# Mamba and FFN layers on one core: the FFN's down product from two f16 halves to f32, with another order of its tiles

**Profiler page.** One profiled execution on the slowest core, in us unless ns is written; L12 is line 12 of the kernel. 1 busy time (PEld: TensorE's weight loads), 2 busy tenths in 40 slices (PEclk: granted clock), 3 DMA queues, 4 the chain that ended last, 5 costly groups with the idle time before them and its releaser, 6 DMA issues. The chain is left out here.

```text
span 1079.6 us, 15264 instructions
## 1 busy us (share of the span) xinstructions
PE 764.5 (71%) x4328; PEld 543.1 (50%) x4328; DVE 854.6 (79%) x1673; ACT 471.4 (44%) x1145; POOL 685.7 (64%) x473
## 2 busy tenths in 40 slices
PE   3887798562677776417676858867768765878798
PEld 2555675351545454315454536546546434555475
DVE  6983538979989797999898989957889799994233
ACT  4443653452655433437544444436744334441121
POOL 2430108846789978557898989951779797992000
PEclk9998698876589898856999979987889896998899
DMA  9982300120101133101012421002010341003100
GB/s 304 323 261 84 114 7 1 40 59 20 41 0 40 39 105 109 59 0 41 1 39 76 131 67 37 3 20 98 2 40 0 98 117 40 1 1 98 39 1 19
DMA packets 40861, 69.52 MB, mean 64 GB/s; under 512 B 4032, under 2 KB 18624, under 8 KB 40800
## 3 DMA queue, kind: packets, MB, share of 16 engines
q1 hardware_dynamic: 40800, 68.82, 20.1%
HBM read 66.58 MB, written 2.23 MB: 64 GB/s over the span
## 5 line engine op out<-in xcount | busy, mean ns | idle before, releaser
L372 POOL TENSOR_TENSOR scanbuf<-u,scanbuf 128x1024 f32<-128x1024 f32 x128 | 302.6, 2365 | 44.6 <-DVE u L1047 44.6
L1151 PE MATMUL gu<-xT_f,wg 128*128 128x256 f16 x1344 | 190.4, 299 | 122.3 <-DVE hT_f L895 110.6
L533 ACT ACTIVATE dA<-delta,a_sb 128x256 f32<-128x256 f32 x512 | 216.1, 474 | 81.9 <-DVE st L794 81.6
L381 POOL TENSOR_TENSOR scanbuf<-scanbuf 128x512 f32<-128x512 f32 x128 | 174.2, 1361 | 115.5 <-DVE scanbuf L809 114.6
L1151 PEld LDWEIGHTS gu<-xT_f,wg 128*128 (+1 forms) x1344 | 136.4, 106 | 175.6 <-issue 99.9
L794 DVE TENSOR_TENSOR_SCAN st<-dA,carry,scanbuf 128x256 f32<-128x256 f32 x256 | 177.1, 740 | 8.8 <-ACT dA L533 4.3
L1151 PE MATMUL gu<-xT_f,wu 128*128 128x256 f16 x1344 | 180.9, 289 | 0.0
L809 DVE TENSOR_TENSOR scanbuf<-st,scanbuf 128x512 f32<-128x512 f32 x256 | 172.2, 677 | 1.1
L794 DVE TENSOR_TENSOR_SCAN st<-dA,scanbuf 128x256 f32<-128x256 f32 x256 | 161.9, 681 | 12.0 <-issue 5.1
L388 POOL TENSOR_TENSOR y<-y,scanbuf 128x512 f32<-128x512 f32 x128 | 162.6, 1270 | 11.4 <-POOL scanbuf L381 0.4
L1166 PE MATMUL acc<-wd,hT_f 128*128 (+1 forms) x672 | 160.5, 390 | 6.3 <-DVE hT_f L895 6.3
(11 more groups left out here) (86 smaller groups left out, 844.3 us busy)
## 6 DMA issues: line engine op xcount, KB each, us to landing
stream<-in_wstream SPq DMA_DIRECT2D x96, 256.0 KB, 2.6
scanbuf<-bc_scratch SPq DMA_DIRECT2D x32, 512.0 KB, 4.6
scanbuf<-in_gate_q SPq DMA_DIRECT2D x6, 512.0 KB, 4.8
scanbuf<-in_gate_s SPq DMA_DIRECT2D x6, 512.0 KB, 5.9
scanbuf<-in_up_q SPq DMA_DIRECT2D x6, 512.0 KB, 6.9
scanbuf<-in_up_s SPq DMA_DIRECT2D x6, 512.0 KB, 8.4
y<-in_down_q SPq DMA_DIRECT2D x12, 256.0 KB, 4.0
y<-in_down_s SPq DMA_DIRECT2D x12, 256.0 KB, 5.0
```

The costliest lines, as they stand in the source:

```text
L372: nc.gpsimd.tensor_tensor(wbuf[:, 2 * h:2 * h + 2, :, :], u2[:, c % 2, bass.ds(2 * jj, 2), :].unsqueeze(2).to_broadcast([P, 2, QN, T]), bc ...
L381: nc.gpsimd.tensor_tensor(zbuf[:, h, 0, :, :], zbuf[:, h, 0, :, :], zbuf[:, h, 1, :, :], ALU.add).then_inc(zz_s[h], 1)
L533: ins = nc.scalar.activation(dA[k % 2][:, i, :], tile(delta2[:, c % 2, :, :], j), ACT.Exp, scale=a_sb[:, p, bass.ds(j, 1), a:a + 1].rearra ...
L1151: ins = nc.tensor.matmul(gu[s][:, which, :], w[:, a, k, bass.ds(it * 256 + s * P, P)], xT16[:, b, k, :], start=(k == 0 and a == b), stop=( ...
```

**Starting point.**

| what | value |
| --- | --- |
| time, median of 3 (range) | 1080.92 us (1077.8 to 1081.58) |
| profiled execution: its time / its span | 1081.34 / 1079.6 us |
| mean granted TensorE clock | 0.859 |
| busy: TensorE (PE) | 764.5 us, 71% |
| busy: DVE | 854.6 us, 79% |
| busy: ACT | 471.4 us, 44% |
| busy: POOL | 685.7 us, 64% |
| DVE idle ahead of the update of x (L871), ended by a down matmul | 21.9 us, 8 times |
| DMA, HBM read and written | 66.58 MB, 2.23 MB |

**Task.**

```python
def _L0_ffn_ref(x, gate_q, gate_s, up_q, up_s, down_q, down_s):   # H = 512, I = 1792
    Wg = dequant(gate_q, gate_s)      # q * s, s per group of 128 inputs
    Wu = dequant(up_q, up_s)
    Wd = dequant(down_q, down_s)
    gate_score = jax.nn.silu(jnp.einsum('bsh,ih->bsi', x, Wg))
    intermediate = gate_score * jnp.einsum('bsh,ih->bsi', x, Wu)
    return jnp.einsum('bsi,hi->bsh', intermediate, Wd)

x = x + 0.5 * _L0_ffn_ref(_layernorm(x, axis=-1), ...)
x = x + _L0_attn_ref(_layernorm(x, axis=-1), ...)     # the Mamba layer
x = x + 0.5 * _L0_ffn_ref(_layernorm(x, axis=-1), ...)
```

**Modification.** The down weights are kept as one f32 array, written by DVE's multiply itself, and h as one f32 array in SBUF, written by DVE's second multiply itself. The high and low copies of h (ACT, DVE) and of the down weights (ACT, DVE, POOL) are gone, and each down product is one f32 matmul in place of three f16 ones; gate and up stay as they were. In all FFN stages but the first, TensorE now goes tile by tile: gate and up of tile n, then down of tile n-1. Before the next stage's early transposes it now does down of the last tile but one.

```diff
-        wd = sb("wd", [P, 2, IT, H], F16)
+        wd = sb("wd", [P, IT, H])
...
-        hT = hT_f[:, :].bitcast(F16).rearrange("p (s h t) -> p s h t", s=2, h=2)
+        hT = hT_f[:, :].rearrange("p (s t) -> p s t", s=2)
...
# ACT
-                def h_high(it, s):
...
-                    nc.scalar.activation(hT[:, s, 0, :], gu[s][:, 1, :], ACT.Copy).then_inc(hhi_s, 1)
-
                 def step(it, pas, jj):
                     for s in range(2):
                         tanh(it, s)
                         decay(pas, jj, 2 * s)
                         decay(pas, jj, 2 * s + 1)
-                        h_high(it, s)
...
# DVE
+            def multiply_down(i, half, b):
+                for s in range(2):
+                    dve.wait_ge(stage_s[b][s], half * 32 + 32)
+                    nc.vector.scalar_tensor_tensor(tile(wd[:, :, :], i * 2 + s), stg_q[b][:, s, 0:H], SW, stg_s[b][:, s, 0:H],
+                                                   ALU.mult, ALU.mult).then_inc(prep_mul[s], 1)
...
                 def h_part(it, s):
                     n = IT * f + 2 * it + s
                     dve.wait_ge(a_s, n + 1)
-                    nc.vector.scalar_tensor_tensor(gu[s][:, 1, :], tbuf[:, s, :], 0.5 * SH / (SX * SW) ** 2, gu[s][:, 1, :],
+                    if not (isinstance(it, int) and it == 0):
+                        dve.wait_ge(down_s, (IT - 1) * f + 2 * it + s - 1)
+                    elif f:
+                        dve.wait_ge(acc_s, TT * f)
+                    nc.vector.scalar_tensor_tensor(hT[:, s, :], tbuf[:, s, :], 0.5 * SH / (SX * SW) ** 2, gu[s][:, 1, :],
                                                    ALU.mult, ALU.mult).then_inc(h_s, 1)
-
-                def low_part(it, s):
-                    n = IT * f + 2 * it + s
-                    dve.wait_ge(hhi_s, n + 1)
-                    nc.vector.tensor_tensor(hT[:, s, 1, :], gu[s][:, 1, :], hT[:, s, 0, :], ALU.subtract).then_inc(hlo_s, 1)
...
                     scan(pas, jj, 2 * s + 1)
                     times_c(pas, jj, 2 * s)
-                    low_part(it, s)
                     times_c(pas, jj, 2 * s + 1)
...
# TensorE: gate_up, then down
                     if not first(f, it):
-                        pe.wait_ge(hlo_s, n - 1)
+                        pe.wait_ge(h_s, n - 1)
...
-                    pe.wait_ge(hlo_s, n + 1)
+                    pe.wait_ge(h_s, n + 1)
                     for tt in range(TT):
-                        for a, b in ((0, 0), (0, 1), (1, 0)):
-                            ins = nc.tensor.matmul(acc[tt][:, :], hT[:, s, a, tt * P:(tt + 1) * P], tile(wd[:, b, :, :], it * 2 + s),
-                                                   start=(starts and a == b), stop=(ends and a == 1))
+                        ins = nc.tensor.matmul(acc[tt][:, :], hT[:, s, tt * P:(tt + 1) * P], tile(wd, it * 2 + s), start=starts, stop=ends)
...
+                else:
+                    down(0, 0, None)
+                    with pe.Fori(1, last) as it:
+                        gate_up(it, 0, None)
+                        down(it - 1, 1, None)
+                        gate_up(it, 1, None)
+                        down(it, 0, None)
+                    gate_up(last, 0, None)
+                    down(last - 1, 1, None)
+                    gate_up(last, 1, None)
+                    down(last, 0, None)
                 if behind((layer, c)) in EARLY:
                     transposes(behind((layer, c)))
-                for s in range(2):
-                    down(last, s, 2 * last + 2)
+                down(last, 1, 2 * last + 2)
```

More of the change, by code:

```diff
@@ L170, in macaron_kernel @@
         hT_f = sb("hT_f", [P, 2 * T])
-        hT = hT_f[:, :].bitcast(F16).rearrange("p (s h t) -> p s h t", s=2, h=2)
+        hT = hT_f[:, :].rearrange("p (s t) -> p s t", s=2)
         ur = sb("ur", [P, 2, HIST + T])
         conv_x = [ur, xn[:, :, 0:HIST + T]]
-        conv_a = [tbuf, hT_f[:, :].rearrange("p (s t) -> p s t", s=2)]
+        conv_a = [tbuf, hT]
         hist = sb("hist", [P, DT, HIST])
@@ L218, in macaron_kernel @@
         xhi_s, xlo_s = sem("xT_hi"), sem("xT_lo")
-        gu_s, t_s, a_s, h_s, hhi_s, hlo_s, down_s = (sem(n) for n in ("gu_done", "tanh_done", "a_done", "h_done", "h_hi", "h_lo", "down_used_h"))
+        gu_s, t_s, a_s, h_s, down_s = (sem(n) for n in ("gu_done", "tanh_done", "a_done", "h_done", "down_used_h"))
         acc_s, x_s = sem("acc_done"), sem("x_updated")
@@ L444, in ffn @@
                 if (layer, c) == STAGES[0]:
[L445 to L451, removed]
+                    up_low(0, 0)
+                    up_low(1, 1)
+                    with g.Fori(2, IT // 2) as i:
+                        up_low(i, 0)
                 prepare(nxt)
@@ L454, in ffn, with up_low @@
                 run_pass(passes[1])
-            def up_low(i, n, b):
-                g.wait_ge(prep_hi[1], n + 1)
+            def up_low(i, b):
+                g.wait_ge(prep_hi[1], i + 1)
                 nc.gpsimd.tensor_tensor(wu[:, 1, :, bass.ds(i * 256, 256)], stg_w[b][:, 1, :].rearrange("p (k o) -> p k o", k=KH),
                                         wu[:, 0, :, bass.ds(i * 256, 256)], ALU.subtract).then_inc(prep_lo[1], 1)
-            def down_low(i, n, b):
-                g.wait_ge(prep_hi[1], n + 1)
-                nc.gpsimd.tensor_tensor(tile(wd[:, 1, :, :], i * 2 + 1), stg_w[b][:, 1, 0:H], tile(wd[:, 0, :, :], i * 2 + 1), ALU.subtract).then_inc(prep_lo[1], 1)
             def mamba(c, pas, nxt):
@@ L546, in gate_up_high @@
                                          ACT.Copy).then_inc(prep_hi[s], 1)
-            def down_high(i, n, b):
-                for s in range(2):
-                    act.wait_ge(prep_mul[s], n + 1)
-                    nc.scalar.activation(tile(wd[:, 0, :, :], i * 2 + s), stg_w[b][:, s, 0:H], ACT.Copy).then_inc(prep_hi[s], 1)
             def ffn(layer, c, passes, nxt):
@@ L578, in step, with gate_up_down @@
                         decay(pas, jj, 2 * s + 1)
-                        h_high(it, s)
                 if f == 0:
-                    def with_weights(i, high_0, high_1):
+                    def gate_up_down(i):
                         tanh(i, 0)
-                        high_0()
-                        h_high(i, 0)
+                        gate_up_high(i + 2, i * 2 + 2, 0)
                         tanh(i, 1)
[L588 to L592, removed]
                     last = IT // 2 - 1
@@ L599, in ffn @@
                         gate_up_down(i)
-                    with_weights(last - 1, lambda: down_high(last - 1, 2 * last, 0), lambda: down_high(last, 2 * last + 1, 1))
+                    step(last - 1, None, 0)
                     step(last, None, 0)
@@ L843, in rest, with multiply @@
                     finish(REST.get(stage), k)
-            def multiply(half, b, width):
+            def multiply(half, b):
                 for s in range(2):
@@ L850, in multiply, with gate_low @@
                     if not first(half):
-                        dve.wait_ge(prep_lo[s], half * 2 + (b - 1))
-                    nc.vector.scalar_tensor_tensor(stg_w[b][:, s, 0:width], stg_q[b][:, s, 0:width], SW, stg_s[b][:, s, 0:width],
+                        dve.wait_ge(prep_lo[s], 1 if isinstance(half, int) and half == 1 else half + 1)
+                    nc.vector.scalar_tensor_tensor(stg_w[b][:, s, :], stg_q[b][:, s, :], SW, stg_s[b][:, s, :],
                                                    ALU.mult, ALU.mult).then_inc(prep_mul[s], 1)
-            def gate_low(i, n, b):
-                dve.wait_ge(prep_hi[0], n + 1)
+            def multiply_down(i, half, b):
[3 more added lines that the diff above has]
+                                                   ALU.mult, ALU.mult).then_inc(prep_mul[s], 1)
+            def gate_low(i, b):
+                dve.wait_ge(prep_hi[0], i + 1)
                 nc.vector.tensor_tensor(wg[:, 1, :, bass.ds(i * 256, 256)], stg_w[b][:, 0, :].rearrange("p (k o) -> p k o", k=KH),
                                         wg[:, 0, :, bass.ds(i * 256, 256)], ALU.subtract).then_inc(prep_lo[0], 1)
-            def down_low(i, n, b):
-                dve.wait_ge(prep_hi[0], n + 1)
-                nc.vector.tensor_tensor(tile(wd[:, 1, :, :], i * 2), stg_w[b][:, 0, 0:H], tile(wd[:, 0, :, :], i * 2), ALU.subtract).then_inc(prep_lo[0], 1)
             def add_acc(kind, c, scale):
@@ L910, in ffn, with gate_up_down @@
                 if f == 0:
-                    def with_weights(i, width, low_0, low_1):
-                        multiply(i + 1, 0, width)
+                    def gate_up_down(i):
+                        multiply(i + 1, 0)
                         a_part(i, 0)
                         h_part(i, 0)
-                        low_0()
-                        low_part(i, 0)
-                        multiply(i + 1, 1, H)
+                        gate_low(i + 2, 0)
+                        multiply_down(i, i + 1, 1)
                         a_part(i, 1)
```

(38 more changed lines are left out.)

**Estimate beforehand.** The prediction took three engines to set the time in turns: TensorE in the last FFN stage, POOL in scan stages, DVE elsewhere. Gains of 6.5 + 3 + 17 + 4, about 31 us, gave 1050 us, range 1032 to 1066 us.

**Effect.** Change in run time: -2.8%.

| | before | after |
| --- | --- | --- |
| time, median | 1080.95 us | 1051.07 us |
| span of the profiled execution | 1079.6 us | 1046.6 us |
| mean granted clock | 0.859 | 0.875 |
| PE / DVE / ACT / POOL busy | 764.5 / 854.6 / 471.4 / 685.7 us | 800.1 / 805.4 / 431.6 / 675.3 us |

The ratio is 0.9723 (95% interval 0.9707 to 0.974): faster by 2.8%. One of the four executions of the changed kernel took 1252.49 us at a granted clock of 0.632; the median is over all four, the ratio over the other three. DVE lost 49 us of work and ACT 40 us; TensorE has 36 us more, which the prediction had the other way round.

A forecast was written before the change was run, and what follows sets the result against it.

The forecast's parts named there:

- the price of an f32 matmul: Last FFN stage, TensorE: 429 ns per f32 matmul against 216 ns for each of three f16; a turn's down 2.59 to 1.72 us.
- a last stage 5 to 8 us shorter: Last FFN stage: cheaper downs over six turns give 5 us; with the stage's end, 5 to 8 us.
- POOL as the limit of the half turn: Five FFN stages with two scan passes: POOL's three operations fill the 4.9 us half turn; about 1 us a stage gained.
- The 1 us for each of these stages: Five FFN stages with two scan passes: POOL stays, idle under 7 of 90 us, so about 1 us a stage gained.
- The gains in the scan stages and at their edges: Five FFN stages with two scan passes and their edges: about 17 us in all.
- 2 us more for the three behind a Mamba input stage: FFN stages where softplus work keeps DVE the limit: 2 us more each.
- DVE's 21.9 us of waiting for the last downs: Stage edges: DVE's update of x waits 21.9 us for last downs, 2.7 us a stage; 2.5 us counted for each.
- The first stage: First FFN stage: DVE and DMA both near full; DVE loses some 1.5 us a turn, transfers nothing, 4 us gained.
- The second FFN stage: Second FFN stage, turns without scan work: cheaper f32 downs give 3 us.
- The case for a slower kernel: Scan stages: f32 passes at low clock and PE waiting for h make TensorE the limit, 1095 us; slower given 0.02.

**Why the time came out near the forecast although steps of it were wrong.**

The forecast was 1050 us, 31 us less than before; the kernel took 1051.07 us (ratio 0.9723, interval 0.9707 to 0.974), 30 us less. That the total fits is luck: against the profiled spans, which differ by 33.0 us, the last FFN stage was forecast 12.1 us too short, the second and the first together 3.4 us too short, the scan stages and what follows them 16.7 us too long, and 1.3 us in the Mamba input stages were in no term.

**The main cause.** The kernel got faster because gaps in the scan work of POOL and DVE closed, not because DVE has less to do. In the five FFN stages with two scan passes and the four Mamba output stages the time fell by 33.7 us, from 641.2 to 607.5 us, and POOL was busy for 525.8 us of it before and for 525.0 us after. 22.9 us of this are in the three FFN stages that follow a Mamba input stage, and 7.1 us in the four Mamba output stages, where an FFN stage's end is felt. In the three, ACT's high copy of h, which waits for DVE's h and for an older down product, stood in ACT's queue ahead of the softplus and the next tanh, and DVE and then POOL waited for it: seven gaps of POOL, of 1.60 to 2.75 us, 14.5 us in all, and none of them after. At stage ends DVE waited up to 5.3 us for twelve late down matmuls.

With one ACT pass over h per tile put back at that place the kernel took 1067.38 us, and in the three stages, now 6.9 us longer, 6.8 us of such POOL gaps were back. With TensorE's former order put back it took 1066.22 us: the output stages gave up all their gain, the three stages 7.4 us with 7.3 us of POOL gaps, and DVE waited 62.0 us for down products. With a DVE pass of 415 ns put back in 78 tiles, of the low copy's kind, it took 1053.89 us, 3 us more for 32 us of work; DVE was then as busy in the nine stages as before the change (554.1 and 553.2 us), and they took 609.9 us. The order alone, with the f16 halves kept, gave 1073.95 us, a quarter of the gain. So copies and order belong together: without the copies DVE writes h straight into the buffer that the down product reads, which is cheap only when that product comes early.

Of the 33.7 us of the nine stages, the order put back alone returned 15.2, ACT's pass 11.4 and DVE's 2.4; 4.7 us were isolated by no run, and effects taken one by one need not add up. In the three stages alone the same sum leaves 7.8 of 22.9 us, but 7.3 us of scan work only moved behind the stages' ends there, since the next transposes wait for h and no longer for its low half, 2.1 us later.

**The step that failed: the price of an f32 matmul.** The prediction read "eight f32 matmuls of 512 columns in 3.43 us, 429 ns each", hence a down product cheaper than three f16 matmuls, and a last stage 5 to 8 us shorter. But each f32 matmul leaves two records: the eight are four, of 858 ns, and three f16 ones take 648 ns. The profile itself says so, 128 records for the 64 f32 down products of the Mamba output stages. The down of a tile went from 1.30 to 1.72 us, and the last stage from 64.1 to 69.7 us: 5.6 us slower instead of about 6.5 us faster. This agrees with the Trainium skill, "FP8 and Floating Point Precision", section "TensorE Precision Notes", by which true FP32 goes through the array in four passes: an estimate of four times 216 ns is 864 ns, measured are 858. With one f16 matmul per product (low halves left out) the last stage took 54.2 us and the kernel 1025.28 us.

**POOL as the limit of the half turn** held: 4.89 us before, 4.88 us after, and 4.89 us with the extra DVE pass. The 1 us for each of these stages that the prediction drew from it was too low because of the gaps between half turns.

**The gains in the scan stages and at their edges were undersized.** The prediction had 17 us for the five FFN stages with two passes and what follows them; measured are 22.9 + 3.7 + 7.1, or 33.7 us. Its own terms (1 us and 2.5 us for each of five stages, 2 us more for the three behind a Mamba input stage) add up to 23.5 us, or to 18.5 us if the 2.5 us hold the 1 us, and not to 17. DVE's 21.9 us of waiting for the last downs was taken as 2.7 us in each of eight stages; 19.4 us of it were at four stage ends, those ahead of the Mamba output stages, 3.9 to 5.3 us each, and there nothing of it was left after. The 4.5 us that remain are in the first, the second and the last FFN stage. Missed was the queue of ACT behind a Mamba input stage, which the prediction took for DVE work: it gave these stages 2 us each beyond the others, and they got 7.6 us each in all, against 1.9 us for the two others.

**The first stage** was given 4 us for DVE's lighter turns. It is 1.7 us shorter, within the 3 us by which this stage scatters between kernels that share its code. DVE fell from 61.7 to 46.35 busy us of 71, but TensorE rose from 59.45 to 64.70, and with one f16 matmul the stage is 5.0 us shorter: what DVE freed, the f32 products took up. **The second FFN stage** was given 3 us for cheaper downs and got 1.9 although they are dearer there too: with one f16 matmul it is 4.9 us shorter still.

**The case for a slower kernel**, TensorE as the limit of the scan stages at a low clock, did not come: taking away three quarters of each f32 down product changes the five stages by 0.5 us together. The low clock that it named, 0.65, was that of a Mamba input stage; in the two windows of FFN stages with scans of the kernel after it was 0.98 and 0.88.

**What to carry to other kernels.**

Count a matmul's price over a run of them from the program's own count, not from the trace's count of records; here one f32 matmul is two records, and dearer than three f16 ones, so it pays only where TensorE has time to spare. When an operation is dropped, look at what stood behind it in its engine's queue and at what it waited for: here 41 us of ACT work put back (98 passes of 0.42 us) cost 16 us, and 32 us of DVE work 3 us. When stages are compared by their lengths, look whether work has moved across their bounds. When a copy between two buffers goes, its producer inherits its waits, so the consumer's order has to be looked at with it.

**What the runs showed of the hardware.**

A DVE operation over 128x256 with two f32 operands in SBUF took 0.41 us in the three of its 78 places where POOL was idle and 1.3 to 1.8 us, until 0.28 us after POOL's pass had ended, in the 75 where a POOL pass over SBUF was under way; with one f32 operand in PSUM, the other and the result f16 in SBUF, the same number of elements took 0.41 us beside the same POOL pass. 32 us of intended work became 120.2 us, and the kernel took 1130.7 us instead of 1051.07. The Trainium skill, "SBUF — State Buffer", section "SBUF: two separate sides", states this as an exclusive lock for the whole instruction, held against a DVE operation with two SBUF inputs when the GpSimd operation reads SBUF; the trace agrees, with the DVE pass ending at 175.30 us and POOL's at 175.03 us.
